# Constant products on TensorE before the first weights, and the first context fetched by ScalarE's queue

## The diff under test

The four loads of the first context pair move from SyncE's queue to the head of ScalarE's program. TensorE, which waited for the first weights and the first context, now first waits for the identity matrix in `ident` and multiplies it by itself twelve times (128 x 128 times 128 columns, float32) into a part of PSUM bank 7 that the values overwrite later.

```diff
@@ SyncE
             for m in range(DC):
                 sp.dma_start(wk_s[:, m, :], wk[:, m, :]).then_inc(wk_in[m], 16)
-                sp.dma_start(ctxs[:, m, :], ctx_in[0, :, m, :]).then_inc(c0_in[m], 16)
             for k in range(2):
                 sp.dma_start(wv_s[:, 2 * k:2 * k + 2, :], wv[:, 2 * k:2 * k + 2, :]).then_inc(wv_in[k], 16)
@@ TensorE
+            pe.wait_ge(const_made, 1)
+            for _ in range(12):
+                pe.matmul(bank[7][:, 0:P], ident[:], ident[:], start=True, stop=True)
             for m in range(DC):
                 pe.wait_ge(wk_lo, m + 1)
                 pe.wait_ge(c0_lo, m + 1)
@@ ScalarE
+            for m in range(DC):
+                act.dma_start(ctxs[:, m, :], ctx_in[0, :, m, :]).then_inc(c0_in[m], 16)
             for m in range(DC):
                 act.wait_ge(wk_in[m], 16)
                 act.copy(wkT[:, HI, m, :], wk_s[:, m, :]).then_inc(wk_hi, 1)
```

## The program it belongs to

```python
q = (layernorm(x) @ Wq.T + bq)      # 512 wide, 16 heads of 32
k = (ctx @ Wk.T + bk)
v = (ctx @ Wv.T + bv)
scores = q k^T * scale + relative_bias, masked, softmax
x = x + (weights @ v) @ Wo.T + bo
x = x + attention_by_distance(layernorm(x))
x = x + feed_forward(x)
```

## The kernel as it stood

| what | before |
|---|---|
| median of 3 runs (lowest to highest) | 811.15 us (810.05 to 814.46) |
| the profiled execution's own time | 812.34 us |
| its span | 810.5 us |
| TensorE busy | 770.1 us, 95% of the span |
| chain that ended last | TensorE 84%, VectorE 10%, ScalarE 2%, DMA 1% |
| first load of the context: issued, its data used from | 1.26 us, 5.98 us |
| the identity matrix is made by GpSimd | 1.98 us |
| TensorE waited for the low part of the context at the start | 7.5 us, once |

### Its profile

The page is one execution under the profiler, slowest core; times in us unless marked ns, Lnnn a source line. Parts: engine busy times, 40 slices in busy tenths (PEclk is TensorE's granted clock), DMA queues, the critical chain, the costliest instruction groups (busy, mean ns, idle before and its releaser), DMA issues.

```text
span 810.5 us, 16035 instructions
## 1 busy us (share of the span) xinstructions
PE 770.1 (95%) x5945; PEld 610.0 (75%) x5945; DVE 496.1 (61%) x917; ACT 329.2 (41%) x644; POOL 356.8 (44%) x444
## 2 busy tenths in 40 slices
PE   6999999999999999999999999889987878999997
PEld 5788788888888888888888888745754447887885
DVE  4830546645755664664575566647599987666564
ACT  4321624434343343434334233221454465455452
POOL 3504565745746655574674662700499400000000
PEclk9986999999999999999999999999999999999999
DMA  8321121120120211112012013200020003444442
GB/s 319 122 105 52 56 73 42 56 86 30 55 84 29 84 55 46 67 55 84 29 55 84 29 33 157 95 2 0 1 79 1 1 27 117 144 142 139 141 137 113
DMA packets 18098, 61.38 MB, mean 76 GB/s; under 512 B 2192, under 2 KB 4880, under 8 KB 15120
## 3 DMA queue, kind: packets, MB, share of 16 engines
q1 hardware_dynamic: 18064, 60.90, 22.1%
HBM read 58.80 MB, written 2.10 MB: 75 GB/s over the span
## 4 chain that ended last, share of the span: by engine, by line
PE 84%; DVE 10%; ACT 2%; issue 2%; DMA 1%; DVEq 0%; SPq 0%; ACTq 0%
PE bank L479 71%; PE bank L686 3%; PE bank L518 3%; PE bank L535 2%; DVE p L1322 1%; DVE Pn L1139 1%; PE bank L526 1%; DVE hqsq L1286 1%; DVE dq L1284 1%; DVE s L1320 1%; DVE m L1313 1%; DVE lg L1310 1%; DMA ctxs<-in_ctx 1%; ACT pbd L975 1%; PE bank L658 0%
## 5 line engine op out<-in xcount | busy, mean ns | idle before, releaser
L479 PE MATMUL bank<-ctxT,wkT 128*128 128x512 f32 x768 | 188.8, 396 | 7.5 <-DVE ctxT L1105 7.5
L479 PE MATMUL bank<-wvT,ctxT 128*128 128x512 f32 x768 | 189.3, 396 | 0.0
L479 PEld LDWEIGHTS bank<-ctxT,wkT 128*128 128x128 f32 x768 | 141.9, 190 | 35.4 <-issue 7.4
L479 PEld LDWEIGHTS bank<-wvT,ctxT 128*128 128x128 f32 x768 | 140.9, 188 | 27.6
L389 POOL TENSOR_TENSOR ctxT<-ctxs,ctxT 128x2048 fp32r<-128x2048 f32 x15 | 69.1, 4606 | 100.5 <-ACT ctxT L848 100.5
L479 PE MATMUL bank<-xn3T,wT 128*128 128x512 f32 x384 | 92.2, 392 | 2.9 <-issue 2.9
L844 ACT COPY V<-bank 128x512 f32<-128x512 f32 x64 | 37.6, 587 | 137.8 <-PE bank L479 137.5
L1139 DVE TENSOR_TENSOR Pn<-bank,biasmask 128x257 f32<-128x257 f32 x128 | 49.8, 421 | 69.7 <-PE bank L479 45.7
L1156 DVE COPY PT<-bank 128x512 f32<-128x512 f32 x64 | 43.9, 688 | 77.5 <-PE bank L518 77.5
L479 PEld LDWEIGHTS bank<-xn3T,wT 128*128 128x128 f32 x384 | 71.9, 188 | 19.6 <-issue 3.7
L907 ACT ACTIVATE Pn<-Pn,nmax 128x257 f32<-128x257 f32 x128 | 63.9, 503 | 51.1 <-DVE nmax L1144 51.1
(11 more groups left out here) (145 smaller groups left out, 1045.4 us busy)
## 6 DMA issues: line engine op xcount, KB each, us to landing
ctxs<-in_ctx SPq DMA_DIRECT2D x15, 1024.0 KB, 4.8
w_int<-in_ffn_w SPq DMA_DIRECT2D x24, 512.0 KB, 3.6
w_scan<-in_ffn_w SPq DMA_DIRECT2D x16, 576.0 KB, 3.7
w_int<-in_ffn_w SPq DMA_DIRECT2D x24, 256.0 KB, 2.6
xres<-in_x_bt SPq DMA_DIRECT2D x2, 1024.0 KB, 11.0
xres<-in_x_tb SPq DMA_DIRECT2D x1, 2048.0 KB, 8.9
out<-xres SPq DMA_DIRECT2D x4, 512.0 KB, 3.1
masku<-in_mask SPq DMA_DIRECT2D x16, 64.2 KB, 4.3
```

Source lines behind the costliest of these rows:

```text
L479: ins = pe.matmul(dst, lhs(a), rhs(b), start=first and n == 0, stop=last and n == len(passes) - 1)
```

## Timing with the edit

New time over old: 0.9942, so faster.

The kernel takes 807.64 us with the change (median of 13 runs, 805.75 to 811.41) against 812.43 us for the kernel before in the same comparison (13 runs, 809.94 to 814.67). The ratio is 0.9942 with a 95% interval of 0.9924 to 0.9960: faster by 0.6%, or 4.7 us (3.2 to 6.2). The two profiled spans are 810.5 and 805.9 us.

The account below looks back on a forecast made before the run. The first context quarter's arrival, then TensorE, was taken to set the end where the change acts. Likeliest was 811.15 - 0.8 = 810.35 us; a partial clock lift moved it to the predicted 810.0 us, range 807.2 to 812.2.

Parts of the forecast that it names:

- the likeliest case: Kernel start: clock mostly stays low, only the earlier context quarter saves time, 811.15 - 0.8 = 810.35 us.
- the lifted clock: First key products on TensorE: the identity products raise the half clock, saving up to 2.75 us; 3 in 10.
- The feared delay by ScalarE's table load: Kernel start: table load goes ahead of the context loads, their first quarter lands 0.85 us later, giving 812.0 us.
- the price of an identity product: TensorE's start: 0.116 us each at full clock, twelve 1.4 us, or about 2.8 us at half, ending near 4.8 us.
- a short burst and a gap: TensorE before the keys: products ending nearly 2 us before the first key product could start mostly leave the clock low.
- The first term: Kernel start: on its own queue the first context quarter is cast at about 5.0 instead of 5.98 us, counted 0.8 us.
- The rival's number: Key products at the start: earlier context plus raised clock, 811.15 - 0.8 - 2.75 = 807.6 us; 3 in 10.

## Looking back

### Why the prediction held its range and missed its mechanism

**The main cause.** The twelve identity products have TensorE begin its key products close to full clock instead of at half. The 48 key products take 11.61 instead of 13.79 us (the 48 value products, at full clock, 11.05), and the value batch behind them ends 2.46 us earlier. That is about half of the 4.7 us measured; in which stage the other half arises stays open, but it too comes with the identity products. With the identity products alone, and the context loads left on SyncE's queue, the kernel took 808.51 us, a ratio of 0.9943 to the kernel before, where the whole change gives 0.9942 (0.9924 to 0.9960). With ScalarE's queue alone it took 811.89 us, 0.9977. The Trainium skill's "TensorE: Matmul & The Clock Gate" (Part 1, "What's actually happening") says that the throttled clock is the default and that activity releases it; the trace agrees: after 7.47 us without work the first keys of the kernel before ran at most four to a microsecond, later six.

**The direction and the range were right.** Faster was forecast, at 810.0 us with a range of 807.2 to 812.2, and 807.64 us were measured. But the likeliest case, in which the identity products leave the clock low and only the earlier data counts, was not what happened; the lifted clock had 3 chances in 10. The prediction put 0.85 on a change within half a per cent, and 0.6% (0.4 to 0.8) lies at or beyond that edge. That the range held is in part luck. The feared delay by ScalarE's table load did not occur: the context loads were issued from 0.81 us on, and the table load followed them at 2.77 us.

**The step that failed: the price of an identity product.** The prediction took 0.116 us each at full clock from a group of 32 records that took 3.7 us, so twelve should end near 4.8 us, 2 us before the keys. But a float32 multiplication of the program leaves two records. The 32 records were 16 multiplications, 0.23 us each, and in the new trace the twelve are 24 records and 5.49 us. They end at 7.5 us, half a microsecond after the first weights and context are ready (6.99 us). There is no gap:

```profile
2.04 5.49 PE bank L562 x24
7.54 22.16 PE bank L478 x96
```

These are two neighbours in the chain of waits of the changed kernel; in the kernel before the same 96 products took 24.69 us. What the prediction said of a short burst and a gap was borne out in the main when it was made so: with six products, ending near 5.0 us with 2.42 us of idle time behind them, the keys ran at four to a microsecond until 11 us, took 12.76 us, and the kernel took 810.07 us. The reasoning on the clock was right in the main, and its input was wrong by a factor of two.

**The first term was mis-sized and then hidden.** The context on its own queue was to save 0.8 us. The low part of the first context quarter is ready 0.33 us earlier (6.99 instead of 7.32), because the weight quarter beside it lands later: it is cast at 5.04 instead of 4.37 us. And TensorE is busy with identity products until 7.5 us, so none of the 0.33 us reaches the keys. Beside those products the queue adds nothing that could be measured (0.9942 against 0.9943).

**The rival's number fits for other reasons.** For a lifted clock the prediction gave 811.15 - 0.8 - 2.75 = 807.6 us. The start gave 2.46 us in all, not 3.55; the base was 812.43 us in the comparison; and the other 2.2 us of the gain are in no term of the prediction. That the sum met the measured 807.64 us is luck.

**What was not seen: the rest of the gain.** Between the first query product and the first score product the trace of the changed kernel wins another 1.7 us. There the clock falls to half around the 96 small products of the context's tail (32 columns each). Stretches of the kernel before, then of the changed one (length, busy time and products, granted clock, DMA share, GB/s):

```profile
54.00:56.00 2.00, 2.00 (x12) 0.51 0.95 410
...
72.00:74.00 2.00, 2.00 (x6) 0.50 0.00 0
74.00:76.00 2.00, 2.00 (x9) 0.87 0.00 0
```

```profile
54.00:56.00 2.00, 2.00 (x20) 0.99 0.95 401
56.00:58.00 2.00, 2.00 (x12) 0.50 0.60 254
...
68.00:70.00 2.00, 2.00 (x7) 0.59 0.00 0
70.00:72.00 2.00, 2.00 (x11) 1.00 0.00 0
```

Summed over these stretches the clock is at half for 20.5 us in the one and 13.7 us in the other. That the change makes this stretch shorter is not shown, and the other traces speak against it. With ScalarE's queue alone the keys began at half, as before, and yet the stretch had 13.7 us and the first score product came at 80.24 us, close to the 79.64 us of the whole change; with six identity products it came at 79.50 us. Those kernels took 811.89 and 810.07 us. With GpSimd's first sums held back, the changed kernel had 20.5 us, as the kernel before had.

The granted clock over the whole span (the half clock at the start is not in it, as the column reads 1.00 there) says the same: it averages 0.983 in 60 executions of the kernel before and 0.984 in the 13 of the changed one, while the two traces compared here have 0.980 and 0.987. Among the executions with 0.983 to 0.985 the medians are 811.4 us (25 of the kernel before) and 807.0 us (7 of the changed one). So the clock in the later stages differs mostly from execution to execution, and it does not explain the gain beyond the start. With all but 8 of the 96 tail products left out of both kernels the stretch was gone, and the change was worth 1.5 us (798.79 against 797.26) instead of 4.7; there the collision told of below took 1.6 us of the start, and five runs of each cannot say what is left. Of the 4.7 us, 2.46 are explained, and where the other 2.2 arise stays open. From the first score product to the end the eight traces with the whole tail took 726.3 to 730.9 us, so one trace of each kernel cannot show it.

**A collision that shifts the gain.** Behind the value batch, VectorE makes the low part of the context's tail, a subtraction of 128 x 128. In the trace of before it took 2.08 us, as it stood beside GpSimd's second bias sum and ended with it; with those sums held back to 52 us it took 0.29 us, and the query products began at 34.17 instead of 35.73 us. In the changed kernel it met the first sum and took 2.28 us. So both traces lose about the same there. In all seven traces in which it began beside a sum it took 0.42 to 2.28 us and ended 0.15 us after that sum, however late in the sum it began. But a shift of some tenths decides which sum it meets, if any: with the identity products alone it was done in 0.29 us just ahead of the sums. The Trainium skill's "GPSIMD Engine Reference" (section 1, Specifications) says that GpSimd's way to SBUF is shared with VectorE and that a VectorE instruction with two inputs in SBUF contends for it; this subtraction has two, and 2.08 against 0.29 us agrees.

### What to carry to other kernels

Where TensorE idles at the start for the first weights, products on a constant that last right up to the first real ones let those run at full clock: here 2.5 us from twelve small products (in two other traces they ended 0.2 and 0.7 us before the keys, which still ran at full clock: 11.14 and 11.16 us for 48), and less when they stop 2.4 us early (six) or run past the data (twenty-four, keys 2 us later). Count a float32 multiplication by the program's calls, not by the records of a group, before its price is taken from a row. And a gain at the start has to be followed through the next stages: a held VectorE instruction took back 1.6 of 2.4 us in one pair of traces. A half-clock stretch that differs between two traces is no effect of a change until other executions of both kernels show the same difference.

### What the runs showed of the hardware

The clock column of these traces reads 1.00 from the start of the span, though the keys of the kernel before run at half until about 13 us; before its first change the column says nothing here, and the number of products in a microsecond (four or six of 512 columns) does. With twenty-four identity products the clock rose near 6 us, about 4 us after the first of them, and stayed up (stretches as above, length, busy time and products, granted clock, DMA share, GB/s):

```profile
4.00:6.00 2.00, 2.00 (x12) 1.00 0.86 170
6.00:7.00 1.00, 1.00 (x12) 1.00 0.94 326
7.00:8.00 1.00, 1.00 (x12) 1.00 1.05 406
```

And a fall of the clock need not cost anything: in the trace of before it was at half from 37 to 40.4 us, yet from the first query product to the next transposition it took 7.98 us (35.73 to 43.71), exactly as with the change at full clock (33.47 to 41.45), since TensorE waits for VectorE's layer norm at the end of it.
